# Cross-attention scores as plain fp32 products, with every engine's order laid out anew

## The edit

Keys and queries are no longer split. ScalarE still writes each of them once from PSUM, now as fp32; VectorE's subtractions that made the low halves are gone; the scores are one fp32 product where there were three fp32r ones. All lists of loads and steps are different; below is TensorE's. In ScalarE's list `qhi` becomes `qbias` and `khi` becomes `kscale`; VectorE's list has no `qlo` and `klo`; the other steps have other places, and some another engine. Of the loads, x0 goes from the sixth to the ninth place, and w1.3, the last piece for the first fold, from the eleventh to the tenth.

```diff
 LOADS = """
-w0.0 w1.0 w1.1 wk.3 w0.1 x0 w1.2 w0.2 wk.0 w0.3 w1.3 ctx w2.1 wk.1 w2.3 wk.2 w2.2 w2.0 x1 bk wq.0 wq.3 wq.2 wq.1
-wo.3 wo.0 wv.3 wv.0 x2 wo.2 wv.2 bo bv bq wv.1 bf wo.1 x3
+w1.0 w0.0 w1.1 w0.2 w0.1 w1.2 w0.3 wk.1 x0 w1.3 ctx w2.1 wk.0 w2.0 wk.3 wk.2 w2.3 w2.2 wv.3 wq.0 bq wo.0 wq.3 wv.2 x1
+wo.1 wq.2 wq.1 bk bf x2 wv.0 wo.3 wo.2 bv wv.1 bo x3
 """
...
     "tensor": """
-        WH.0.0 W.0.0 HOLD.0.0 HOLD.0.1 WH.0.1 W.0.1 HOLD.0.2 WH.0.2 W.0.2 WH.0.3 W.0.3 XT.0.0 XT.0.1 K.0.0 K.0.1
-        K.0.2 K.0.3 W.1.0 W.1.1 W.1.2 W.1.3 KT.0.0 Q.0.0 Q.0.1 XT.1.0 Q.0.2 Q.0.3 XT.1.1 S.0.0 Q.1.0 Q.1.1 Q.1.2
-        Q.1.3 XT.2.0 XT.2.1 S.0.1 V.0.0 T.0.0 T.0.1 Q.2.0 Q.2.1 T.0.2 S.1.0 T.0.3 T.0.4 T.0.5 T.0.6 Q.2.2 Q.2.3
-        T.0.7 X.0.0 S.1.1 X.0.1 XT.3.0 O.0.0 O.0.1 XT.3.1 S.2.0 Z.0.0 T.1.4 T.1.5 F.0.0 T.1.6 T.1.7 Q.3.0 Q.3.1
-        Q.3.2 X.1.0 X.1.1 S.2.1 Q.3.3 O.1.0 O.1.1 T.2.4 Z.0.1 S.3.0 Z.1.0 F.0.1 F.1.0 T.2.5 T.2.6 T.2.7 T.3.0 X.2.0
-        X.2.1 S.3.1 T.3.1 O.2.0 Z.1.1 O.2.1 F.1.1 T.3.2 T.3.3 T.3.4 T.3.5 T.3.6 T.3.7 X.3.0 X.3.1 Z.2.0 O.3.0 O.3.1
-        Z.2.1 F.2.0 Z.3.0 F.2.1 Z.3.1 F.3.0 F.3.1 F.3.2
-""",
+        HOLD.0.0 WH.0.0 W.0.0 HOLD.0.1 WH.0.1 WH.0.2 W.0.1 W.0.2 WH.0.3 HOLD.0.2 W.0.3 XT.0.0 XT.0.1 K.0.0 K.0.1 K.0.2
+        K.0.3 W.1.0 W.1.1 W.1.2 W.1.3 KT.0.0 Q.0.0 Q.0.1 Q.0.2 Q.0.3 XT.1.0 XT.1.1 S.0.0 Q.1.0 Q.1.1 Q.1.2 XT.2.0 Q.1.3
+        XT.2.1 S.0.1 T.0.0 V.0.0 T.0.1 T.0.2 Q.2.0 Q.2.1 S.1.0 T.0.3 Q.2.2 T.0.4 T.0.5 T.0.6 T.0.7 Q.2.3 X.0.0 X.0.1
+        S.1.1 XT.3.0 XT.3.1 O.0.0 O.0.1 T.1.4 T.1.5 Q.3.0 S.2.0 T.1.6 Z.0.0 Q.3.1 F.0.0 T.1.7 Q.3.2 X.1.0 X.1.1 S.2.1
+        O.1.0 O.1.1 T.2.4 Q.3.3 Z.0.1 S.3.0 T.2.5 Z.1.0 F.0.1 T.2.6 T.2.7 F.1.0 X.2.0 X.2.1 S.3.1 T.3.0 T.3.1 T.3.2
+        O.2.0 Z.1.1 T.3.3 O.2.1 T.3.4 F.1.1 T.3.5 T.3.6 T.3.7 X.3.0 X.3.1 Z.2.0 O.3.0 O.3.1 Z.2.1 F.2.0 Z.3.0 F.2.1
+        Z.3.1 F.3.0 F.3.1 F.3.2
+    """,
...
-        keys = [sb(f"keys{h}", [P, C, KEYS], F32R) for h in (HI, LO)]
+        keys = sb("keys", [P, C, KEYS])
...
-        q = [[sb(f"q{h}{i}", [P, C, TOK], F32R) for h in (HI, LO)] for i in range(2)]
+        q = [sb(f"q{i}", [P, C, TOK]) for i in range(2)]
...
-            def keys_high(*_):
+            def scale_keys(*_):
                 act.wait_ge(ready["KT"], 1)
-                nc.scalar.mul(keys[HI][:].rearrange("p c k -> p (c k)"), ps[:, KT_BANK], SCALE).then_inc(k_hi, 1)
+                nc.scalar.mul(keys[:].rearrange("p c k -> p (c k)"), ps[:, KT_BANK], SCALE).then_inc(keys_done, 1)
...
-            def queries_high(t, c):
+            def bias_queries(t, c):
                 act.wait_ge(in_b["q"], 16)
                 wait(act, ready["Q"], C, t, c)
 
                 wait(act, ready["S"], HALVES, t - 2, c // CH)
-                nc.scalar.activation(q[t % 2][HI][:, c], bank("Q", t, c)[:, 0:TOK], ACT.Identity,
-                                     bias=b_q[:, c:c + 1]).then_inc(q_hi, 1)
+                nc.scalar.activation(q[t % 2][:, c], bank("Q", t, c)[:, 0:TOK], ACT.Identity,
+                                     bias=b_q[:, c:c + 1]).then_inc(q_done, 1)
 
...
-            def keys_low(*_):
-                dve.wait_ge(k_hi, 1)
-                flat = "p c k -> p (c k)"
-                nc.vector.scalar_tensor_tensor(out=keys[LO][:].rearrange(flat), in0=ps[:, KT_BANK], scalar=SCALE,
-                                               in1=keys[HI][:].rearrange(flat).bitcast(F32), op0=ALU.mult,
-                                               op1=ALU.subtract).then_inc(k_lo, 1)
...
-            def queries_low(t, c):
-                wait(dve, q_hi, C, t, c)
-                nc.vector.scalar_tensor_tensor(out=q[t % 2][LO][:, c], in0=bank("Q", t, c)[:, 0:TOK],
-                                               scalar=b_q[:, c:c + 1], in1=q[t % 2][HI][:, c].bitcast(F32),
-                                               op0=ALU.add, op1=ALU.subtract).then_inc(q_lo, 1)
...
             def scores(t, half):
-                pe.wait_ge(k_lo, 1)
-                wait(pe, q_lo, C, t, CH * (half + 1) - 1)
+                pe.wait_ge(keys_done, 1)
+                wait(pe, q_done, C, t, CH * (half + 1) - 1)
 
                 wait(pe, exp_done, UNITS, t if half else t - 1, (half * HG - 1) % UNITS)
                 for i in range(SLOTS):
                     c, s = divmod(i, SUB)
-                    for a, b in RHS_LOW_LAST:
-                        for h in range(HG):
-                            rows = slice(HD * h, HD * (h + 1))
-                            last = nc.tensor.matmul(by_slot(ps[:, SCORE_BANKS[h]])[:, i],
-                                                    q[t % 2][a][rows, CH * half + c, s * P:(s + 1) * P],
-                                                    keys[b][rows, CH * half + c], start=((a, b) == RHS_LOW_LAST[0]),
-                                                    stop=((a, b) == RHS_LOW_LAST[-1]), tile_position=(HD * h, 0))
+                    for h in range(HG):
+                        rows = slice(HD * h, HD * (h + 1))
+                        last = nc.tensor.matmul(by_slot(ps[:, SCORE_BANKS[h]])[:, i],
+                                                q[t % 2][rows, CH * half + c, s * P:(s + 1) * P],
+                                                keys[rows, CH * half + c], start=True, stop=True,
+                                                tile_position=(HD * h, 0))
                 return last
 
             def transpose_probs(t, n):

```

More of the change, by code:

```diff
@@ L73 @@
-        X.2.1 S.3.1 T.3.1 O.2.0 Z.1.1 O.2.1 F.1.1 T.3.2 T.3.3 T.3.4 T.3.5 T.3.6 T.3.7 X.3.0 X.3.1 Z.2.0 O.3.0 O.3.1
-        Z.2.1 F.2.0 Z.3.0 F.2.1 Z.3.1 F.3.0 F.3.1 F.3.2
-""",
-    "scalar": """
[L77 to L86, removed]
@@ L87 @@
-""",
-    "vector": """
[L89 to L105, removed]
@@ L106 @@
-""",
-    "gpsimd": """
[L108 to L113, removed]
@@ new lines @@
+        O.2.0 Z.1.1 T.3.3 O.2.1 T.3.4 F.1.1 T.3.5 T.3.6 T.3.7 X.3.0 X.3.1 Z.2.0 O.3.0 O.3.1 Z.2.1 F.2.0 Z.3.0 F.2.1
+        Z.3.1 F.3.0 F.3.1 F.3.2
+    """,
+    "scalar": """
+        hi.w0.2 hi.w0.1 hi.w1.2 hi.wk.1 hi.w1.3 hi.wk.0 hi.w2.0 fhi.0.0 fhi.0.1 fhi.0.2 hi.w2.3 fhi.0.3 fhi.1.0 xhi.0.0
+        xhi.0.1 fhi.1.1 qbias.0.0 fhi.1.2 qbias.0.1 kscale.0.0 fhi.1.3 qbias.0.2 hi.wo.2 xhi.1.0 xhi.1.1 qbias.0.3
+        hi.wv.0 exp.0.0 qbias.1.0 exp.0.1 qbias.1.1 exp.0.2 exp.0.3 xhi.2.0 qbias.1.2 xhi.2.1 qbias.1.3 exp.0.4 exp.0.5
+        exp.0.6 exp.0.7 qbias.2.0 qbias.2.1 exp.1.0 qbias.2.2 exp.1.1 exp.1.2 exp.1.3 chi.0.0 qbias.2.3 chi.0.1 xhi.3.0
+        exp.1.4 xhi.3.1 exp.1.5 exp.1.6 exp.1.7 copy.1.4 qbias.3.0 copy.1.5 zhi.0.0 exp.2.0 exp.2.1 qbias.3.1 exp.2.2
+        tanh.0.0 exp.2.3 chi.1.0 chi.1.1 qbias.3.2 exp.2.4 exp.2.5 exp.2.6 exp.2.7 zhi.0.1 qbias.3.3 zhi.1.0 exp.3.0
+        exp.3.1 tanh.0.1 copy.2.6 exp.3.2 copy.2.7 exp.3.3 chi.2.0 chi.2.1 tanh.1.0 copy.3.1 exp.3.4 exp.3.5 exp.3.6
+        zhi.1.1 exp.3.7 tanh.1.1 copy.3.7 chi.3.0 chi.3.1 zhi.2.0 zhi.2.1 tanh.2.0 zhi.3.0 zhi.3.1 tanh.2.1 tanh.3.0
+        tanh.3.1 tanh.3.2
@@ new lines @@
+    """,
+    "vector": """
+        hi.w1.0 hi.w0.0 hi.w1.1 lo.w0.2 hi.w0.3 lo.wk.1 xstat.0.0 lo.w1.3 hi.w2.1 hi.ctx.0 xnorm.0.1 lo.ctx.0 xnorm.0.0
+        lo.w2.0 hi.wk.3 hi.wk.2 lo.wk.2 flo.0.0 hi.w2.2 lo.w2.2 flo.0.1 flo.0.2 flo.0.3 hi.wv.2 flo.1.0 hi.wq.0 xlo.0.0
+        lo.wq.0 xlo.0.1 hi.wv.3 flo.1.1 hi.wq.2 hi.wq.3 lo.wq.3 hi.wq.1 kbias.0.0 lo.wq.2 xstat.1.0 xnorm.1.1 xnorm.1.0
+        hi.wo.1 flo.1.2 flo.1.3 xstat.2.0 xlo.1.0 max.0.0 xlo.1.1 hi.wv.1 max.0.1 xnorm.2.0 rec.0.0 hi.wo.3 max.0.2
+        hi.wo.0 max.0.3 rec.0.1 lo.wv.0 lo.wv.1 xstat.3.0 xlo.2.0 rec.0.2 rec.0.3 max.0.4 copy.0.0 max.0.5 max.0.6
+        xlo.2.1 vals.0.0 rec.0.4 max.0.7 rec.0.5 lo.wo.0 lo.wo.2 copy.0.2 xnorm.3.1 copy.0.1 rec.0.6 xnorm.3.0 max.1.0
+        rec.0.7 max.1.1 copy.0.3 max.1.2 copy.0.4 rec.1.0 copy.0.5 max.1.3 rec.1.1 copy.0.6 copy.0.7 tp.1.0 tp.1.1
+        clo.0.0 rec.1.2 max.1.4 rec.1.3 clo.0.1 max.1.5 max.1.6 rec.1.4 xlo.3.0 tp.1.2 tp.1.3 rec.1.5 max.1.7 xlo.3.1
+        res.0.0 ystat.0.0 rec.1.6 rec.1.7 res.0.1 ynorm.0.0 ystat.0.1 max.2.0 max.2.1 max.2.2 zlo.0.0 copy.1.6 rec.2.0
+        max.2.3 arg.0.0 rec.2.1 copy.1.7 tp.2.0 tp.2.1 clo.1.0 rec.2.2 clo.1.1 rec.2.3 max.2.4 tp.2.2 max.2.5 tp.2.3
+        rec.2.4 max.2.6 res.1.0 ystat.1.0 max.2.7 ynorm.0.1 rec.2.5 ynorm.1.0 rec.2.6 copy.2.4 res.1.1 max.3.0
+        ystat.1.1 rec.2.7 copy.2.5 zlo.0.1 max.3.1 zlo.1.0 rec.3.0 arg.0.1 max.3.2 rec.3.1 max.3.3 res2.0.1 arg.1.0
+        rec.3.2 clo.2.0 clo.2.1 ynorm.1.1 max.3.4 copy.3.0 max.3.5 max.3.6 rec.3.3 rec.3.4 copy.3.2 res.2.0 rec.3.5
+        max.3.7 rec.3.6 zlo.1.1 ystat.2.0 res2.1.0 rec.3.7 res.2.1 copy.3.3 copy.3.4 ystat.2.1 arg.1.1 copy.3.5
+        copy.3.6 ynorm.2.0 clo.3.0 res2.1.1 clo.3.1 zlo.2.0 res.3.0 ystat.3.0 ynorm.2.1 zlo.2.1 ynorm.3.0 res.3.1
+        ystat.3.1 arg.2.0 ynorm.3.1 zlo.3.0 arg.2.1 res2.2.1 zlo.3.1 arg.3.0 arg.3.1 arg.3.2 res2.3.1 res2.3.2
@@ new lines @@
+    """,
+    "gpsimd": """
```

(20 more changed lines are left out.)

## The computation

```python
def _layernorm(x, axis=-1, eps=1e-05): ...
# x (4, 2048, 512), ctx (4, 128, 512), 16 heads of 32, all fp32
def xattn(q, k, v, ...):
    qp = q @ w_q.T + b_q; kp = k @ w_k.T + b_k; vp = v @ w_v.T + b_v
    attn = softmax(einsum('bhtd,bhsd->bhts', qh, kh) * 32 ** -0.5)
    return einsum('bhts,bhsd->bhtd', attn, vh) (heads joined) @ out_w.T + out_b
x = x + xattn(_layernorm(x), ctx, ctx, ...)
x = x + tanh(_layernorm(x) @ weight @ aux_weight1 @ aux_weight2 + bias)
```

## Where the time went without the edit

| what | value |
|---|---|
| time, median of 3 runs | 151.1 us (150.84 to 153.1) |
| the profiled execution: span, slowest core | 149.0 us |
| the eight cores' spans | 147.9 to 149.0 us |
| TensorE matmul busy | 141.7 us (95%), 1222 records |
| VectorE busy | 117.9 us (79%) |
| ScalarE busy | 90.7 us (61%) |
| GpSimd busy | 75.4 us (51%) |
| chain that ended last, by engine | TensorE 71%, DMA 7%, DMA issue 6%, ScalarE 6%, VectorE 5% |
| mean granted TensorE clock of this core | 0.992 |

### Profiler output for the unedited kernel

One profiled execution on the slowest core, in us unless ns is written; L12 is line 12 of the kernel. 1 busy time (PEld: TensorE's weight loads), 2 busy tenths in 40 slices (PEclk: granted clock), 3 DMA queues, 4 the chain that ended last, 5 costly groups with the idle time before them and its releaser, 6 DMA issues.

```text
span 149.0 us, 3445 instructions; the slowest of 8 cores (147.9 to 149.0 us)
## 1 busy us (share of the span) xinstructions
PE 141.7 (95%) x1222; PEld 119.9 (80%) x1222; DVE 117.9 (79%) x247; ACT 90.7 (61%) x342; POOL 75.4 (51%) x77
## 2 busy tenths in 40 slices
PE   7999999999999899999999999999999999999960
PEld 7977776889999889877888979888878895888860
DVE  1549799799999998999979889889668796467550
ACT  3034580652569999797965993959888856011430
POOL 1762311504992899772066550446699990071330
PEclk9999999999999999999999999999999999999996
DMA  5999999999100000002947005836020012000214
GB/s 143 179 331 307 292 346 352 308 290 298 45 4 2 4 0 0 7 0 49 202 98 218 7 2 142 185 69 244 0 75 0 3 68 75 0 0 0 75 70 141
DMA packets 8224, 17.26 MB, mean 116 GB/s; under 512 B 1040, under 2 KB 1296, under 8 KB 7952
## 3 DMA queue, kind: packets, MB, share of 16 engines
q1 hardware_dynamic: 8208, 17.05, 39.0%
HBM read 12.85 MB, written 4.19 MB: 114 GB/s over the span
## 4 chain that ended last, share of the span: by engine, by line
PE 71%; DMA 7%; SPq 6%; ACT 6%; DVE 5%; issue 2%; POOL 1%; DVEq 0%; ACTq 0%
PE ps L662 49%; PE ps L760 7%; DMA w_raw<-in_w 7%; PE ps L771 6%; SPq L414 5%; PE ps L788 5%; ACT probs L491 4%; PE ps L684 3%; DVE neg_max L561 1%; POOL w_lo L301 1%; DVE xn L308 1%; ACT q L512 1%; DVE xn_t L576 1%; DVE q L581 0%; SPq L403 0%
## 5 line engine op out<-in xcount | busy, mean ns | idle before, releaser
L491 ACT ACTIVATE probs<-ps,neg_max 128x128 f32<-128x128 f32 x128 | 45.1, 403 | 6.5 <-DVE neg_max L561 6.5
L465 POOL TENSOR_TENSOR probs<-probs,rden 128x512 f32<-128x512 f32 x32 | 32.8, 1046 | 15.0 <-DVE rden L566 15.0
L491 ACT ACTIVATION_READ_ACCUMULATOR probs<-ps,neg_max 128x1 f32 x128 | 31.0, 242 | 0.0
L561 DVE TENSOR_REDUCE neg_max<-ps 128x4 f32<-128x512 f32 x32 | 20.3, 677 | 0.8 <-PE ps L760 0.8
L662 PE MATMUL ps<-xn_t,wq_hi 128*128 128x256 f32 x128 | 19.7, 285 | 0.1
L662 PE MATMUL ps<-wo_hi,ctx_o 128*128 128x512 f32 x64 | 17.1, 396 | 0.4 <-ACT ctx_o L499 0.2
L662 PEld LDWEIGHTS ps<-xn_t,wq_hi 128*128 128x128 f32 x128 | 16.7, 188 | 0.6 <-DVE probs_t L392 0.3
L459 POOL TENSOR_TENSOR rstd<-ve,minus_half 128x1 f32<-128x1 f32 x8 | 4.6, 582 | 18.6 <-DVE ve L625 18.6
L662 PEld LDWEIGHTS ps<-wo_hi,ctx_o 128*128 128x128 f32 x64 | 11.6, 188 | 3.0 <-issue 0.8
L760 PEld LDWEIGHTS ps<-keys,q 32*128 32x128 f32 x384 | 11.4, 186 | 2.6 <-issue 2.6
L760 PE MATMUL ps<-keys,q 32*128 32x128 f32 x384 | 12.5, 274 | 0.5 <-ACT probs L491 0.4
(11 more groups left out here) (106 smaller groups left out, 311.4 us busy)
## 6 DMA issues: line engine op xcount, KB each, us to landing
w_raw<-in_w SPq DMA_DIRECT2D x8, 256.0 KB, 9.2
x_sb<-in_x SPq DMA_DIRECT2D x4, 512.0 KB, 11.8
passed<-probs SPq DMA_DIRECT2D x8, 256.0 KB, 4.8
probs_t<-passed SPq DMA_DIRECT2D x2, 1024.0 KB, 5.9
out_y<-work SPq DMA_DIRECT2D x7, 256.0 KB, 2.5
w_raw<-in_w_t SPq DMA_DIRECT2D x4, 256.0 KB, 7.0
wk_raw<-in_wk_t SPq DMA_DIRECT2D x4, 256.0 KB, 8.9
wq_raw<-in_wq_t SPq DMA_DIRECT2D x4, 256.0 KB, 11.8
```

The costliest lines, as they stand in the source:

```text
L465: nc.gpsimd.tensor_tensor(unit(t, n), unit(t, n), by_row, ALU.mult).then_inc(norm_done, 1)
L491: last = nc.scalar.activation(unit(t, n)[:, :, i], scores, ACT.Exp, bias=neg_max[:, n, i:i + 1], accum_out=den[:, n, i:i + 1])
L561: nc.vector.tensor_reduce(neg_max[:, n], by_slot(ps[:, SCORE_BANKS[n % HG]]), AX.X, ALU.max, negate=True).then_inc(max_done, 1)
```

## Expected

TensorE, its matmuls busy for 95% of the span, was taken to bound the kernel. Eight score steps, each 0.5 us shorter, gave 151.1 - 4.0 = 147.1 us; with some new waits 147.4 us, range 145.3 to 149.8 us.

## On the chip

Change in run time: +2.0%.

The changed kernel took 154.5 us (median of 4 runs, 153.16 to 155.65) against 151.12 us before: a ratio of 1.0199, 95% interval 1.0137 to 1.026. It is slower, by close to 2%, where 147.4 us and a faster kernel were forecast. The ratio is of fast runs alone and leaves out the run of 155.65 us, in which the cores were in a slower state. The profiled execution took 153.89 us, with a span of 152.0 us on the slowest core at a granted clock of 1.000.

The account below looks back on a forecast made before the run.

Parts of the forecast that it names:

- I count it as nothing either way: Kernel's start: the loads' new order touches a start of 21 us that waits for weights; no gain or loss counted.
- new waits: Whole kernel: some of the 4.0 us gain goes to new waits, so 147.4 us is said for a sum of 147.1 us.
- the floor that was taken: Score steps: a new fp32 group, 0.116 us by the context products, takes the old group's 0.124 us; a step about 1.0 us.
- The removed subtractions: VectorE: about 8 us less work, off the chain nearly everywhere; about 1 us delays the first scores, hidden behind TensorE's other work.
- The way to the other side: TensorE reaches probabilities early, waits twice for a row maximum and four exponentials, 3.3 us each: 153.7 us; slower by over 2%: 0.05.

## Afterwards

### Why the prediction was wrong

The prediction priced the arithmetic and took the new orders as free: "I count it as nothing either way" was said of the loads, and of the lists only that some of the gain would go to new waits, 0.3 us of it in the sum. That is the step that failed. With the fp32 scores alone, in the old orders, the kernel took 149.16 us, a ratio of 0.984. With the new orders as well it took 154.5 us, 1.0199. The orders cost about 5.4 us, over twice what the arithmetic gives. They are the cause of the slowdown.

**The front is the larger part, 3.4 us.** With the order of the first 18 loads and the lists of the first 23 us put back, and all else as in the change, the kernel took 150.8 us, 0.9975 of before, where the changed kernel is at 1.0199. The traces of the slowest cores have the same size: TensorE comes to the keys' transposes, which end its first part (folds, first tile's transposes, keys), at 37.6 us in the changed kernel and at 34.1 us in that one. Over all eight cores it is 36.7 and 34.1 us in the mean, 2.6 us apart, so part of the 3.4 us is the slowest core's alone. Up to there TensorE's waits after the start add up to 3.7 us in the changed kernel and to 0.9 us in that one. In the changed kernel x0 (the first tile's tokens) is loaded ninth and lands at 14.6 us, not at 10.5 us as before. The normalising that the first transposes wait for then falls into a stretch in which GpSimd works too, and the low half of the context, which GpSimd made in the old lists, is made by VectorE between its two parts. The timeline of the changed kernel (start us, us, engine, line, operation, tiles):

```profile
17.25 0.42 DVE L292 CAST ctx_t_hi<-ctx_raw 128x512 fp32r<-128x512 f32 x1
...
17.54 1.29 POOL L299 TENSOR_TENSOR w_lo<-w_raw,w_hi 128x512 fp32r<-128x512 f32 x1
17.75 1.37 DVE L306 TENSOR_SCALAR xn<-x_sb,mv,rstd 128x512 f32<-128x512 f32 x1
...
18.79 1.46 POOL L299 TENSOR_TENSOR wk_lo<-wk_raw,wk_hi 128x512 fp32r<-128x512 f32 x1
19.04 1.76 DVE L299 TENSOR_TENSOR ctx_t_lo<-ctx_raw,ctx_t_hi 128x512 fp32r<-128x512 f32 x1
...
20.72 0.54 DVE L306 TENSOR_SCALAR xn<-x_sb,mv,rstd 128x512 f32<-128x512 f32 x1
...
21.40 1.06 PE L669 MATMUL ps<-ident,xn 128*128 128x128 f32 x8 [1.84 <-DVE xn L306]
```

The same stretch in the kernel with the old front (the one of 150.8 us):

```profile
14.23 0.54 DVE L308 TENSOR_SCALAR xn<-x_sb,mv,rstd 128x512 f32<-128x512 f32 x1
14.69 0.68 DVE L301 TENSOR_TENSOR wk_lo<-wk_raw,wk_hi 128x512 fp32r<-128x512 f32 x1
...
17.93 0.54 DVE L308 TENSOR_SCALAR xn<-x_sb,mv,rstd 128x512 f32<-128x512 f32 x1
```

A normalising takes 0.54 us alone and 1.37 us beside a GpSimd subtraction; a VectorE subtraction of 128x512 takes 0.68 us alone and 1.76 us beside one. The two excesses, 0.83 and 1.08 us, come to 1.91 us, near the 1.84 us that TensorE waits there. This is read from the trace; no run took the overlap away by itself, and a normalising that did not stand behind the context's low half would have ended earlier too. The other waits of the front are 0.9 us for a low half on GpSimd, which has three subtractions nearly in a row, and twice 0.5 us for low halves on VectorE. How much is the late x0 and how much the new split of casts and subtractions stays open: with the loads' order alone put back the kernel went to 159.47 us, through a 2.9 us wait for w0.2 (a piece of the first fold's weights) and a granted clock of 0.50 behind it until 19.5 us, and tells neither.

**The rear is the rest, about 2.0 us.** That is the distance from the kernel with the old front and new rear (0.9975) to the one with all old lists (0.984). From the keys' transposes to the end of the span the slowest core has 114.6 us in the first and 112.6 us in the second. Two large waits are new. In the new rear VectorE makes five more of the probability copies (18 against 13), and two stretched low halves of the output weights stand in front of them. In the changed kernel:

```profile
60.68 2.53 DVE L299 TENSOR_TENSOR wo_lo<-wo_raw,wo_hi 128x512 fp32r<-128x512 f32 x2
...
63.14 0.68 DVE L390 COPY probs_t<-ps 128x512 f32<-128x512 f32 x1
...
64.55 0.68 DVE L390 COPY probs_t<-ps 128x512 f32<-128x512 f32 x1
...
65.28 0.66 PE L755 MATMUL ps<-ident,probs 128*128 128x128 f32 x4 [1.33 <-DVE probs_t L390]
```

With three of these copies given back to ScalarE that wait fell to 0.2 us, a wait of 1.5 us for ScalarE's copy came up later, and the time stayed at 154.16 us. The second wait is for the half of the second tile that goes through memory. Its four transposes on VectorE begin at 65.4 us with the old lists and the last begins at 68.1 us; in the changed kernel they begin at 71.2 us and end at 78.4 us, and the copying behind them takes 12 us more. The chain of the changed kernel goes through it:

```profile
77.17 1.22 DVE probs L616 x2
...
79.99 6.17 DMA passed<-probs
...
86.18 5.87 DMA probs_t<-passed
92.05 0.14 issue
92.18 1.93 PE ps L772 x32
```

TensorE stands 0.9 us for it, and 1.9 us with the old front, when it comes earlier; with all old lists it does not wait there. That these two waits make up the 2.0 us is argued: together they are 2.2 us in the changed kernel and 3.3 us with the old front, against 0.9 us for an exponential that only the old lists have. No run took out the second one.

**The arithmetic.** The forecast was 0.5 us less a score step, from 0.124 us for a group of four records, and 4.0 us less in all. The step went from 1.49 to 1.10 us, 0.137 us a group, so 0.39 us less and 3.1 us in all, of which 2.4 us reached the end in the old orders. A plain fp32 group of 128 columns costs a little more than the floor that was taken. The Trainium skill, "FP8 and Floating Point Precision", TensorE Precision Notes, says that a true FP32 product takes four passes through the array. If passes alone set the price, four against three would have made the step 1.99 us; the trace has 1.10 us, so at this small shape it is not by passes.

**VectorE.** The removed subtractions were called off the path, and so they look: with the fp32 scores alone the gain was no more than the score steps account for. That kernel has 17 VectorE instructions less, about 8.3 us, and VectorE was busy for 111.6 us, 6.3 us less than before. The new lists put 9.2 us back, of which part is the same work drawn out: a subtraction for wk took 0.74 us in the mean before and 1.34 us after.

**The way to the other side** was named as TensorE running into probabilities that are not ready, at 153.7 us. The size was near the 154.5 us measured by luck, for the place was wrong: the waits are for normalised x, for low halves of weights, for copies and for a transfer. The one wait for an exponential is 0.2 us. The measured 1.0199 lies on the border between "within 2%" (0.37) and "slower by over 2%" (0.05). The 0.58 for faster by over 2% was far too high, for a change that touches every list and whose lists were not held against the trace before.

### What to carry to other kernels

A change that bundles new arithmetic with a new schedule has two prices. Walk the new lists through the old trace's landing times and durations, above all the first 25 us, and ask for each moved step what it now waits behind. On the chip, run the arithmetic alone in the old order first: here it gave 0.984 where the bundle gave 1.0199. Don't judge a schedule by swapping one of its lists or loads alone: old loads under new lists cost 5% here, through one piece that came late and a clock that halved behind the wait. Read the granted clock of every experiment before its time is put down to the edit.

### What the runs showed that was not expected

VectorE operations with both operands in SBUF, and the normalising with one, run up to about two and a half times as long while GpSimd works: 1.76 us in place of 0.68 us and 1.37 us in place of 0.54 us above. VectorE's 18 copies out of PSUM took 0.66 to 0.68 us each, also the one at 63.14 us, beside a GpSimd addition (62.63 to 64.34 us). The Trainium skill, "SBUF — State Buffer", Who interferes with whom, says that the two engines share one pair of ports, which a VectorE operation with two inputs in SBUF needs against a GpSimd one that reads SBUF, as does one in a two-port mode, and that the second to issue "fully blocks" until the first is done. The trace agrees for the subtraction: the one that began at 19.04 us ended at 20.80 us, 0.55 us after GpSimd's operation (18.79 to 20.25 us). Busy time alone hides this, since all 1.76 us count as busy.

Giving the changed kernel the load order of the kernel before made it 3.2 points slower still (1.0521 against 1.0199), although 12.85 MB were read in either order.

A wait of TensorE can cost twice. With old loads under new lists it stood 2.9 us, and the granted clock was then 0.50 until 19.5 us: four 128x512 matmuls took 1.91 us, where 1.09 us is their time at 1.00. In the changed kernel a wait of 1.84 us left the clock at 1.00.
